# Cross attention: order of the scalings, of the first value copies and of the output product

### What is the reference?

```python
xn = layernorm(ctx, ln_x_g, ln_x_b)            # ctx: the 32 x 128 x 128 context
ln = layernorm(x, ln_l_g, ln_l_b)              # x: the output of the stage before
q = (ln @ Wq).reshape(b, m, h, d).transpose(0, 2, 1, 3)
kv = jnp.concatenate([xn @ Wkv, ln @ Wkv], axis=1).reshape(b, n + m, 2, h, d)
k, v = kv[:, :, 0].transpose(0, 2, 1, 3), kv[:, :, 1].transpose(0, 2, 1, 3)
sim = jnp.einsum('bhid,bhjd->bhij', rmsnorm(q, qn_g) * scale, rmsnorm(k, kn_g))
sim = jnp.where(padded_mask, sim, max_neg)
attn = jax.nn.softmax(sim, axis=-1)
out = jnp.einsum('bhij,bhjd->bhid', attn, v).transpose(0, 2, 1, 3).reshape(b, m, h * d)
x = _layernorm(x + out @ Wout + bout)
```

### What does the change do?

There are four moves; no instruction is added or removed. On VectorE, the scaling of a query or key chunk by its norm stands one slot later (three slots after the chunk's own instead of two) and behind the slot's copy out of `tq_b`. The normalisation of the two inputs (`zn`) stands in slot 5 instead of slot 4. On ScalarE, the copies of the first two value chunks (slot 2) stand each behind a pair of exponentials of that slot instead of both behind all four. On TensorE, the output product stands behind the first scores of the next step instead of at the end of its step.

```diff
--- before.py
+++ after.py
@@ -1367,15 +1367,6 @@
                         wait(dve, sq_s, i * NC + (c + 1))
                         nc.vector.tensor_reduce(ss[:, c], sq[:, c % 2].rearrange("s (h d) -> s h d", h=8),
                                                 AX, ALU.add).then_inc(ss_s, 1)
-                    c, i = chunk_at(s, 2, t)
-                    b = p if s >= 2 else (p - 3) % 2
-                    if c in ON_DVE and live(i, NB):
-                        wait(dve, rs_s, i * NC + (c + 1))
-                        wait(dve, raw_s, i * NC + (c + 1))
-                        nc.vector.tensor_tensor(qk[:, (i * NC + c) % RING].rearrange("s (h d) -> s h d", h=8),
-                                                qk[:, (i * NC + c) % RING].rearrange("s (h d) -> s h d", h=8),
-                                                rs[:, c].unsqueeze(2).to_broadcast([S, 8, DH1]), ALU.mult
-                                                ).then_inc(qk_s, 1)
                     c, i3, b3 = QK_AT.get(s), t - 3, (p - 3) % 2
                     if c in TQ_DVE and live(i3, NB):
                         wait(dve, tq_p, i3 * NC + (c + 1))
@@ -1385,6 +1376,14 @@
                         nc.vector.tensor_scalar(dst, tq_b[:].rearrange("p (c s) -> p c s", c=4),
                                                 K.colsx[:, 4:5] if c < 2 else K.qg[:], None, ALU.mult
                                                 ).then_inc(tq_d, 1)
+                    c, i = chunk_at(s, 3, t)
+                    if c in ON_DVE and live(i, NB):
+                        wait(dve, rs_s, i * NC + (c + 1))
+                        wait(dve, raw_s, i * NC + (c + 1))
+                        nc.vector.tensor_tensor(qk[:, (i * NC + c) % RING].rearrange("s (h d) -> s h d", h=8),
+                                                qk[:, (i * NC + c) % RING].rearrange("s (h d) -> s h d", h=8),
+                                                rs[:, c].unsqueeze(2).to_broadcast([S, 8, DH1]), ALU.mult
+                                                ).then_inc(qk_s, 1)
                     i, b = t, p
                     if s == 1 and live(i, NB):
                         nc.vector.bn_stats(bn[:, 0], K.CTX[:, i, :]).then_inc(stat, 1)
@@ -1393,7 +1392,7 @@
                         for n in range(2):
                             wait(dve, stat, i * 2 + (n + 1))
                             nc.vector.bn_aggr(mv[:, b, n], bn[:, n]).then_inc(agg, 1)
-                    if s == 4 and live(i, NB):
+                    if s == 5 and live(i, NB):
                         wait(dve, rst, i + 1)
                         wait(dve, n_p, i - 1)
                         for n, src in enumerate((K.CTX, K.X)):
@@ -1440,6 +1439,12 @@
                 wait(act, ss_s, i * NC + (c - 1))
                 nc.scalar.activation(sq[:, c % 2], qk[:, (i * NC + c) % RING], ACT.Square).then_inc(sq_s, 1)
 
+            def value_copy(i, b, n):
+                wait(act, v_p, i * 4 + (n + 1))
+                wait(act, pv_p, (i - 1) * 8)
+                src, c0 = V[n][0], V[n][1] - KV - INNER
+                nc.scalar.copy(v[:, b, src, c0:c0 + 512], proj[n % 2][:]).then_inc(v_c[n % 2], 1)
+
             def body(t, p):
                 i2, b2, i3, b3 = t - 2, p, t - 3, (p - 3) % 2
                 i4, b4, i5, i6, b6 = t - 4, p, t - 5, t - 6, p
@@ -1461,6 +1466,8 @@
                                                             ACT.Exp, bias=neg_max[:, b4, h:h + 1],
                                                             accum_out=den[:, b4, h:h + 1])
                             last.then_inc(ex, 1)
+                            for n in V_AT.get(s, ())[odd:odd + 1]:
+                                value_copy(i4, b4, n)
                     if s % 2 == 1 and live(i5, NB):
                         wait(act, pT_p, i5 * 8 + (s + 1))
                         wait(act, pv_p, i5 * 8 + (s - 3))
@@ -1482,12 +1489,9 @@
                         dst = qT[:, b3, half] if c < 2 else kT[:, b3, half, 1 if c < 4 else 0]
                         nc.scalar.activation(dst, tq_b[:].rearrange("p (c s) -> p c s", c=4), ACT.Copy,
                                              scale=K.colsx[:, 4:5] if c < 2 else K.qg[:]).then_inc(tq_a, 1)
-                    if live(i4, NB):
+                    if s % 2 and live(i4, NB):
                         for n in V_AT.get(s, ()):
-                            wait(act, v_p, i4 * 4 + (n + 1))
-                            wait(act, pv_p, (i4 - 1) * 8)
-                            src, c0 = V[n][0], V[n][1] - KV - INNER
-                            nc.scalar.copy(v[:, b4, src, c0:c0 + 512], proj[n % 2][:]).then_inc(v_c[n % 2], 1)
+                            value_copy(i4, b4, n)
             steps(NB, LAG, body)
 
         @block.tensor
@@ -1521,6 +1525,13 @@
                                                 v[:, b, src, 64 * h:64 * h + 64], probT[:, s % 4, 2 * n + src],
                                                 start=(src == 0), stop=(src == 1), skip_group_check=True)
                 last.then_inc(pv_p, 1)
+
+            def result(i, b):
+                wait(pe, oT_s, i * 2 + 2)
+                wait(pe, r_s, i)
+                for c in range(C):
+                    last = nc.tensor.matmul(y_ps, oT[:, b, c], K.wout[:, c, :], start=(c == 0), stop=(c == C - 1))
+                last.then_inc(y_p, 1)
 
             def body(t, p):
                 i2, b2, i3, b3 = t - 2, p, t - 3, (p - 3) % 2
@@ -1549,6 +1560,8 @@
                                                         skip_group_check=True)
                                 if n:
                                     last.then_inc(s_p, 1)
+                    if s == 0 and live(t - 7, NB):
+                        result(t - 7, (p - 7) % 2)
                     if s % 2 == 0:
                         i, b = (i5, b5) if s else (i6, b6)
                         if live(i, NB):
@@ -1601,12 +1614,6 @@
                     for n in range(2):
                         last = nc.tensor.transpose(n_ps[:, S * n:S * n + S], zn[:, p, n], K.ident[:])
                     last.then_inc(n_p, 1)
-                if live(i6, NB):
-                    wait(pe, oT_s, i6 * 2 + 2)
-                    wait(pe, r_s, i6)
-                    for c in range(C):
-                        last = nc.tensor.matmul(y_ps, oT[:, b6, c], K.wout[:, c, :], start=(c == 0), stop=(c == C - 1))
-                    last.then_inc(y_p, 1)
             steps(NB, LAG, body)
 
 
```

### Where does the old version spend its time?

One profiled execution on the slowest core, in us unless ns is written; L12 is line 12 of the kernel. 1 busy time (PEld: TensorE's weight loads), 2 busy tenths in 40 slices (PEclk: granted clock), 3 DMA queues, 4 the chain that ended last, 5 costly groups with the idle time before them and its releaser, 6 DMA issues. The chain is left out here.

```text
span 1743.1 us, 36395 instructions
## 1 busy us (share of the span) xinstructions
PE 1512.0 (87%) x12020; PEld 1145.7 (66%) x12020; DVE 1348.1 (77%) x3290; ACT 1199.2 (69%) x3064; POOL 1077.4 (62%) x1410
## 2 busy tenths in 40 slices
PE   5999997689999858847999999999999999998565
PEld 3666665467777747725777777777777777776232
DVE  3777774768878658757888889889889888985685
ACT  3777774445555467537888778878888877875585
POOL 2445454247776647568677777767767777760387
PEclk9999999889999979968999999999999999999555
DMA  7200000053333100000000000000000000000000
GB/s 194 68 2 2 2 2 2 1 94 98 102 89 98 57 1 1 1 1 1 2 2 2 1 2 2 2 2 1 2 2 2 2 2 2 2 2 1 5 22 23
DMA packets 39545, 38.94 MB, mean 22 GB/s; under 512 B 7065, under 2 KB 27521, under 8 KB 39233
## 3 DMA queue, kind: packets, MB, share of 16 engines
q1 hardware_dynamic: 39360, 36.63, 8.1%
HBM read 34.39 MB, written 2.23 MB: 21 GB/s over the span
## 5 line engine op out<-in xcount | busy, mean ns | idle before, releaser
L1286 POOL TENSOR_TENSOR e_rs<-e_ssm,minus_half 128x8 f32<-128x8 f32 x192 | 330.1, 1719 | 16.0
L1460 ACT ACTIVATE e_prob<-psum,e_neg_max 128x256 f32<-128x256 f32 x512 | 236.0, 473 | 148.3 <-DVE e_neg_max L1348 111.0
L1502 PE MATMUL psum<-e_w_part,e_nT_part 128*128 128x512 f32 x960 | 293.1, 425 | 15.1 <-ACT e_v L1490 11.1
L812 POOL TENSOR_TENSOR c_hid_part<-wg,c_hid_part 128x512 fp32r<-128x512 f32 x112 | 166.2, 1502 | 93.3 <-ACT c_hid_part L871 93.3
L1348 DVE TENSOR_REDUCE e_neg_max<-psum 128x2 f32<-128x512 f32 x256 | 163.7, 681 | 68.0 <-PE psum L1547 66.2
L1502 PEld LDWEIGHTS psum<-e_w_part,e_nT_part 128*128 128x128 f32 x960 | 164.8, 193 | 46.5 <-ACT e_v L1490 18.0
L1284 POOL TENSOR_SCALAR e_ssm<-e_ss 128x8 f32<-128x8 f32 x192 | 70.2, 366 | 186.2 <-DVE e_ss L1368 186.2
L1564 PE MATMUL psum<-ident,e_prob 128*128 128x128 f32 x1024 | 161.8, 281 | 9.8 <-DVE e_probT L1354 7.7
L367 ACT ACTIVATE a_prob<-psum,a_neg_max 128x128 f32<-128x128 f32 x512 | 139.7, 390 | 19.1 <-DVE a_neg_max L303 19.1
L1362 DVE TENSOR_SCALAR e_prob<-e_prob,e_rden 128x256 f32<-128x256 f32 x512 | 146.1, 349 | 4.5
L1564 PEld LDWEIGHTS psum<-ident,e_prob 128*128 128x128 f32 x1024 | 112.5, 141 | 44.1 <-issue 40.2
(11 more groups left out here) (265 smaller groups left out, 3721.0 us busy)
## 6 DMA issues: line engine op xcount, KB each, us to landing
c_wide<-comb_rows SPq DMA_DIRECT2D x32, 256.0 KB, 3.4
c_wide<-comb_rows SPq DMA_DIRECT2D x16, 224.0 KB, 3.0
c_wide<-comb_rows SPq DMA_DIRECT2D x16, 192.0 KB, 3.2
c_wide<-comb_rows SPq DMA_DIRECT2D x16, 160.0 KB, 3.0
ctx_tok<-in_ctx SPq DMA_DIRECT2D x4, 512.0 KB, 7.0
c_wide<-comb_rows SPq DMA_DIRECT2D x16, 128.0 KB, 3.2
out_dram<-f_xo SPq DMA_DIRECT2D x32, 64.0 KB, 1.6
x_tok<-in_x SPq DMA_DIRECT2D x4, 448.0 KB, 6.8
```

What stands on the lines that cost most here:

```text
L812: nc.gpsimd.tensor_tensor(hidp[1][:, n % PARTS], hid[:, n % RING], hidp[0][:, n % PARTS].bitcast(F32), ALU.subtract).then_inc(hl_s, 1)
L1286: nc.gpsimd.tensor_tensor(rs[:, c], ssm[:, c], K.half[:, 0:8], ALU.pow).then_inc(rs_s, 1)
L1460: last = nc.scalar.activation(prob[:, b4, h], score[odd][:, 256 * n:256 * n + 256], ACT.Exp, bias=neg_max[:, b4, h:h + 1], accum_out=den[: ...
L1502: last = nc.tensor.matmul(dst, nTp[m][:, i % 4, src], w_p[n][:, c0:c0 + 512], start=(k == 0), stop=(k == 2))
```

### How fast was the old version?

| | |
|---|---|
| time, median of 3 runs | 1744.05 us (1743.17 to 1744.13) |
| the profiled execution: time, span | 1744.92 us, 1743.1 us |
| busy over the span: PE, DVE, ACT, POOL | 87%, 77%, 69%, 62% |
| the 600 us from 900 to 1500 us: PE idle for a copy by DVE at L1587 | 10.2 us in 23 waits |
| the same stretch: PE idle for a copy by ACT at L1502 | 8.1 us in 24 waits |
| granted TensorE clock from 900 to 1500 us | 1.00 |

### Did it help?

About level: a run takes 0.22% more time than it did.

The changed kernel took 1748.21 us (median of 11 runs, 1745.66 to 1749.27) against 1744.42 us for the kernel before (11 runs, 1743.17 to 1745.16). The ratio is 1.0022, with a 95% interval from 1.0014 to 1.0029, so it is about 4 us slower. The profiled execution took 1749.24 us, its span is 1747.5 us.

A forecast was written before the change was run, and what follows sets the result against it. TensorE was taken to set the pace, busy 96.65 of 100 us. From a ceiling of 0.78 us per step (25 us), some was taken back for lag, leaving 0.55 us over 31 steps, 17 us: 1727 us, range 1717 to 1742.

The forecast's parts named there:

- Both old waits go: TensorE's waits for the query copy (0.44 us) and value copies (0.34 us) both vanish, at most 0.78 us per step.
- The new wait is small: In the steady step, a new wait of 0.2 to 0.3 us may appear as ScalarE frees a projection bank later.
- The lag that was forecast: Scalings, maxima and exponentials of slots 3 and 4 lag by up to 0.8 us; net gain 0.55 us per step.
- The forecast wait for a `proj` bank: After the lag in slots 3 and 4, ScalarE frees a projection bank later: possibly 0.2 to 0.3 us.
- The output product costs nothing: TensorE's 1.95 us output product changes place only; VectorE's maxima start sooner but its transposes wait: counted as nothing.
- The strongest way to the other side: Later exponentials and transposes delay the chain over 1 us per step, costing TensorE 0.2 us beyond 0.78 saved: about 1750 us.

### Why was the prediction wrong?

Forecast were 1727 us, with a range from 1717 to 1742 us; measured were 1748.21 us against 1744.42 us, 0.22% slower. The main cause is one scaling of VectorE that the change laid beside a scaling of GpSimd: it takes 1.33 us instead of 0.68 us, once per step, and TensorE waits for what stands behind it.

**Both old waits go: right.** TensorE's waits for the query copy (10.2 us) and for the first value copy (8.1 us in the 600 us from 900 to 1500 us, together 0.78 us per step) do not appear in the changed kernel. With the value copies alone put back, the kernel took 1758.3 us instead of 1748.21 us, and TensorE waited 14.0 us for them again; that part of the change is a gain of about 10 us.

**The new wait is small: wrong, and the main cause.** The prediction took back 0.2 to 0.3 us per step: VectorE and ScalarE would lag by up to 0.8 us, and TensorE would wait for a `proj` bank that ScalarE frees later. It had no term for an instruction that gets longer in its new place. The new wait measured 24.0 us in 23 steps, 1.04 us per step in two waits, more than was saved, and it is for another copy: VectorE's copy of the transposed probabilities (`probT`) out of the bank that the next transposes use. The change moved one scaling from slot 0 into slot 1, on top of GpSimd's scaling of another chunk. The two don't run side by side: VectorE's takes 1.33 us instead of 0.68 us. The maxima of slot 2 and the copy of `probT` behind them come that much later, and TensorE needs this copy 1.6 us after it has begun to compute the first two value chunks in slot 2. That this is the cause was shown from both sides. With GpSimd's scaling cut to 8 columns (the other 504 stay unscaled) and VectorE's program untouched, the scaling took 0.68 us, TensorE's wait fell from 24.0 to 6.4 us and the kernel to 1728.57 us. With the same scaling moved behind the statistics of its slot, about 0.6 us later, it took 0.70 us, the wait fell to 10.2 us and the kernel to 1733.98 us.

It is the meeting that costs, not that scaling: with the scaling back in slot 0, GpSimd's ran against the normalisation of probabilities instead, four instructions that took 1.97 us in place of 1.14 us, and the kernel took 1755.3 us.

The Trainium skill has this rule in "SBUF — State Buffer", section "Who interferes with whom": VectorE and GpSimd share a pair of SBUF ports. A VectorE instruction with two inputs in SBUF is held up by a GpSimd one that reads SBUF, one with a single input outside the two-port modes is not, and whoever starts first keeps the pair. The traces agree: the scaling with two SBUF inputs started 0.27 us after GpSimd's and ended 0.56 us after it, 0.65 us late in all, while sums of squares (0.68 us) and statistics (0.28 us) beside the same GpSimd instruction kept their length. Where VectorE's scaling came first, at 1312.89 us, GpSimd's at 1313.10 us took 1.38 us instead of 1.04 us.

**The lag that was forecast is there too, and larger.** It can be read where the meeting is taken away. With the scaling behind the statistics the kernel was about 10 us faster than before by its ratio of 0.9940, inside the forecast's range, but its step is 0.26 us shorter than before and not 0.55 us. Two waits for `probT` are left, 0.43 us per step. The forecast wait for a `proj` bank also appears, in slot 5: from the start of TensorE's products there to the next scores it takes 1.76 us in the changed kernel, with the weight loads waiting for ScalarE's copy, and 1.57 us in the kernel before.

**The output product costs nothing: wrong by 0.2 us per step.** The prediction had the idle time of VectorE only change place, and that held: 44.1 us before the row maxima became 42.0 us before the copy of `probT`, and with the product put back TensorE's wait stayed at 23.7 us. But TensorE takes 4.40 us instead of 4.20 us for the same matmuls from the `zn` transposes to those of the probabilities; so it does in all five kernels with the product behind the scores, and takes 4.20 us in all three with the product at the end of the step. With the product alone put back the kernel took 1742.17 us, with a step 0.20 us shorter; on top of the moved scaling, putting it back took the step from 25.39 to 25.18 us and the ratio to the kernel before from 0.9940 to 0.9902, between 6 and 7 us. The order before had all matmuls on the whole array together (`zn`, product), then the scores on 64 rows, then the products of probabilities and values on 64 columns, then whole again: three changes of shape. The product between scores and values makes four. That the fourth change is what costs the 0.2 us is not shown: no run changed the number of changes by other means. The Trainium skill says in "TensorEngine Tiling (Array Packing)", section "Key Properties", that a change of tiling mode drains the engine. The 0.2 us would fit that.

**The strongest way to the other side** was named as a delay of the chain scores, maxima, exponentials, with 1750 us. The delay came, but the two reasons given for it did not make it in the main. With the output product back TensorE waited 23.7 us instead of 24.0 us. With the value copies back behind the exponentials the larger of the two waits for `probT` stayed, 18.1 us in 23; the smaller was gone, but TensorE had just waited for a value copy there, so what the later exponentials add to it stays open. That 1750 us is near the measured time is luck.

The sum of the steady step: 0.86 us of idle time became 1.03 us, and 24.79 us of work became 24.95 us, together 25.65 to 25.98 us. This split counts short waits as work. From start to start of TensorE's groups of matmuls (medians of the 23 steps) it reads: 0.60 us back at the query copy, 0.53 us at the value copy and 0.25 us around the transposes of slot 7, 1.38 us in all; against it 0.91 and 0.43 us at the two waits for `probT`, 0.19 us at the `proj` bank and 0.20 us at the output product, 1.73 us in all (the difference of 0.35 us is the step's 0.33 us but for rounding). The scaling behind the statistics takes 0.59 us off the 0.91 us, GpSimd's cut scaling 0.64 us, and neither changes another of these terms by more than 0.01 us.

The ramp hid part of the loss: the changed kernel was 5.3 us ahead at 910 us, lost 7.5 us over 23 steady steps and 2.1 us in the last ones. Most of the lead is from one step of the ramp, where TensorE waited 5.29 us for the query copy behind a scaling that itself waited for GpSimd, and now waits 0.83 us; the forecast counted the steady steps alone.

### What carries over to other kernels?

Before an instruction of VectorE moves, look at what GpSimd runs at its new time, not only at VectorE's queue: an instruction's length from its old place is safe only if the same GpSimd work, or none, runs beside it. Here sums (0.68 us) and statistics (0.28 us) kept their length beside GpSimd's scaling of 128x512 values; the product of two SBUF tensors (1.33 us for 0.68 us) and the scaling from SBUF to SBUF (1.97 us for 1.14 us) did not, and moving one instruction past four small ones was worth 14 us. On TensorE, compare a group's time from start to start before and after it moves past matmuls of another shape: here it cost 0.2 us per step without any wait for another engine.

### What did the runs show that was not expected?

A long GpSimd instruction that moves little data held up nothing: the power of 128x8 values (L1286) takes 1.67 us, from 1304.53 to 1306.20 us, and the four normalisations of probabilities ran in 1.14 us from 1304.89 us right beside it. None of the 512 instructions of that line took over 357 ns in the changed kernel, though 64 of the 84 groups of four that the trace shows whole from 900 to 1500 us overlap such a power. Four of them took 1.97 us beside GpSimd's scaling of 128x512 values. The Trainium skill says in "SBUF — State Buffer", section "Who interferes with whom", that whoever issues first gets the pair for the whole instruction. By that, these should have been late beside the power as well; the measurement says otherwise for this small one.

The change also took one such meeting away, off the critical path: the last scaling of `x_tok` on VectorE (SBUF to SBUF) had a median of 486 ns before, where it began at 1322.81 us beside a GpSimd scaling from 1322.17 us, and has 342 ns now that it comes after that scaling.
